# An FFN on rotated tiles: the order of the y and g work on VectorE and ScalarE

### What is the reference?

```python
def _act_quant(x):
    scale = 127.0 / jnp.clip(jnp.max(jnp.abs(x), axis=-1, keepdims=True), EPS)
    return jnp.clip(jnp.round(x * scale), -128.0, 127.0) / scale
...
# x (128, 32, 256) f32; weights (200, 32, 32); w1 (1024, 256); w2 (256, 1024)
y = jnp.einsum('bct,bcd->bdt', x, weights[conditions])
h = bitlinear(y, w1)             # rows of y rounded to 8 bits, w1 to -1, 0, 1
h = jax.nn.gelu(h)
return x + bitlinear(h, w2)      # rows of gelu(h) rounded to 8 bits, w2 to -1, 0, 1
```

### What was edited?

On VectorE, in every even step, the copy of the turned y, y_max, y_step and y_inv of the pair come ahead of the maximum of that tile's g, and the reciprocal of the g maximum follows right behind it. On ScalarE, the rounding of y moves from the odd step to the even step before it, and there stands behind the copy of the turned g. The operations and their sizes are the same. TensorE, GpSimd and the transfers keep their order.

```diff
--- before.py
+++ after.py
@@ -628,13 +628,13 @@
                 s = QUAD * i + k
                 if not isinstance(s, int) or s >= 4:
                     result(s - 4, k)
-                tile_max(s, k)
                 copy_pair(pair - 1, 1 - n)
                 pair_max(pair, n)
+                pair_h_scale(1 - n)
+                pair_step(pair, n)
+                pair_inv(pair, n)
+                tile_max(s, k)
                 tile_rec(s, k)
-                pair_step(pair, n)
-                pair_h_scale(1 - n)
-                pair_inv(pair, n)
 
             w_half = HK // 2 * D
 
@@ -766,9 +766,9 @@
             def step(i, k, stage1_n=None):
                 s = QUAD * i + k
                 gelu(s, k, 2 * i + k // 2)
+                copy_turned(s - 2, (k - 2) % RING)
                 if stage1_n is not None:
                     round_pair(2 * (i + 1) + stage1_n, stage1_n)
-                copy_turned(s - 2, (k - 2) % RING)
 
             def spread(pair, samples):
 
@@ -821,11 +821,13 @@
                                  ACT.Copy, bias=-HALF_OFFSET).then_inc(w2_ready, 1)
             round_pair(2, 0)
             copy_turned(0, 0)
-            step(0, 3, 1)
+            gelu(3, 3, 1)
+            round_pair(3, 1)
+            copy_turned(1, 1)
             with act.Fori(0, QUADS // 2 - 1) as i:
                 for quad in (2 * i + 1, 2 * i + 2):
                     for k in range(QUAD):
-                        step(quad, k, k // 2 if k % 2 == 1 else None)
+                        step(quad, k, k // 2 if k % 2 == 0 else None)
 
             for k in range(QUAD - 1):
                 step(QUADS - 1, k)
```

### What does the profiler show before the change?

How to read it: one execution, slowest core, us unless ns; L and a number is a source line. 1 busy time by engine, 2 the same in 40 slices (tenths; PEclk the granted TensorE clock), 3 DMA queues, 4 the chain that set the end, 5 groups by cost and what they waited for, 6 DMA issues and landing times.

```text
span 110.9 us, 2543 instructions
## 1 busy us (share of the span) xinstructions
PE 93.7 (84%) x685; PEld 64.2 (58%) x696; DVE 91.8 (83%) x214; ACT 85.8 (77%) x117; POOL 67.6 (61%) x121
## 2 busy tenths in 40 slices
PE   0864996597799999899989998999899996899870
PEld 0422862353676767676666666675757574667650
DVE  5369589999789898988988898989898989799950
ACT  4028389269789899888888979798989888899930
POOL 6578765284755565656474747474747474857860
PEclk9997699999999999999999999999999999999999
DMA  2998365662501712272125313631202020202025
GB/s 18 317 278 258 111 201 189 215 189 55 165 0 33 248 65 59 75 215 93 28 92 192 100 19 98 185 101 17 95 0 95 0 95 0 95 3 95 6 95 189
DMA packets 14427, 12.15 MB, mean 109 GB/s; under 512 B 4308, under 2 KB 13652, under 8 KB 14420
## 3 DMA queue, kind: packets, MB, share of 16 engines
q1 hardware_dynamic: 14020, 11.41, 33.7%
q0 software_dynamic: 400, 0.66, 2.1%
HBM read 7.34 MB, written 4.72 MB: 109 GB/s over the span
## 4 chain that ended last, share of the span: by engine, by line
PE 30%; DVE 23%; ACT 19%; issue 15%; DMA 5%; POOL 4%; SPq 1%; ACTq 0%; DVEq 0%; POOLq 0%
PE o_ps L426 8%; ACT g L757 8%; PE h_ps L388 8%; ACT g_t L764 6%; DVE y_max L550 6%; PE y_ps L368 6%; DVE g_max L574 5%; DMA w_in<-in_w 5%; DVE y_t L569 4%; POOL g_int L307 2%; ACT y_mag L748 2%; PE gt_ps L405 2%; DVE x_all L591 2%; PE yt_ps L346 1%; DVE y_step L555 1%
## 5 line engine op out<-in xcount | busy, mean ns | idle before, releaser
L574 DVE TENSOR_REDUCE g_max<-g 128x1 f32<-128x1024 f32 x31 | 37.6, 1213 | 4.0 <-ACT g L757 3.8
L757 ACT ACTIVATE g<-h_ps,h_scale 128x1024 f32<-128x1024 f32 x31 | 34.6, 1117 | 3.4 <-PE h_ps L388 3.4
L307 POOL TENSOR_SCALAR g_int<-g,g_inv 128x1024 int8<-128x1024 f32 x31 | 34.7, 1118 | 2.8
L764 ACT ACTIVATE g_t<-gt_ps 128x1024 bf16<-128x1024 int8 x30 | 30.7, 1024 | 3.4 <-PE gt_ps L405 3.4
L426 PE MATMUL o_ps<-w_t,g_t 128*128 128x256 bf16 x224 | 29.1, 273 | 1.9 <-DVE x_all L591 1.8
L388 PE MATMUL h_ps<-w_t,y_t 128*128 128x512 bf16 x113 | 29.3, 379 | 1.6 <-DVE y_t L569 0.8
L426 PEld LDWEIGHTS o_ps<-w_t,g_t 128*128 128x128 bf16 x224 | 21.1, 98 | 13.0 <-issue 4.5
L303 POOL TENSOR_SCALAR g_inv<-g_rec 128x1 f32<-128x1 f32 x31 | 7.7, 248 | 26.9 <-DVE g_rec L583 26.5
L368 PE MATMUL y_ps<-x_all,mix 128*128 (+1 forms) x64 | 18.3, 410 | 1.9 <-ACT mix L778 1.4
L748 ACT ACTIVATE y_mag<-y_ps,y_inv 128x256 f32<-128x256 f32 x32 | 13.4, 470 | 5.1 <-DVE y_inv L560 5.1
L591 DVE SCALAR_TENSOR_TENSOR x_all<-o_ps,o_scale,x_all 128x256 f32 (+1 forms) x28 | 13.5, 484 | 4.4 <-PE o_ps L426 1.5
(11 more groups left out here) (83 smaller groups left out, 72.5 us busy)
## 6 DMA issues: line engine op xcount, KB each, us to landing
out<-x_all SPq DMA_DIRECT2D x15, 256.0 KB, 2.2
x_all<-in_x SPq DMA_DIRECT2D x7, 512.0 KB, 3.8
w_in<-in_w SPq DMA_DIRECT2D x2, 512.0 KB, 4.5
w_in<-in_w SPq DMA_DIRECT2D x4, 256.0 KB, 3.1
x_all<-in_x SPq DMA_DIRECT2D x2, 256.0 KB, 4.8
mix_dram<-mix_samples SPq DMA_DIRECT2D x1, 512.0 KB, 3.4
mix<-mix_dram SPq DMA_DIRECT2D x24, 16.0 KB, 1.7
out<-x_all SPq DMA_DIRECT2D x2, 128.0 KB, 2.0
```

The lines of the kernel that those rows point to most:

```text
L307: nc.gpsimd.tensor_scalar(g_int[:, k, :], g[:, k, :], g_inv[:, k:k + 1], 1.0, ALU.mult, ALU.mult).then_inc(g_int_ready, 1)
L574: nc.vector.tensor_reduce(g_max[:, k:k + 1], g[:, k, :], AX.X, ALU.max, apply_absolute_value=True).then_inc(g_max_done, 1)
L757: nc.scalar.activation(g[:, k, :], h_ps[k % 2][:, :], ACT.Gelu_apprx_tanh, scale=h_scale[:, k:k + 1]).then_inc(g_ready, 1)
L764: nc.scalar.activation(g_t[:, k, :], turned[:, 0:H // 2].bitcast(I8), ACT.Copy).then_inc(g_t_ready, 1)
```

### How fast was the old version?

| | |
|---|---|
| time, median of 3 (lowest to highest) | 112.41 us (112.2 to 113.35) |
| the profiled execution | 112.69 us, span 110.9 us |
| PE busy | 93.7 us, 84% |
| DVE (VectorE) busy | 91.8 us, 83% |
| ACT (ScalarE) busy | 85.8 us, 77% |
| POOL (GpSimd) busy | 67.6 us, 61% |
| 48 to 96 us of the span, 48.00 us: PE, DVE, ACT busy | 44.91, 43.08, 42.31 us |
| VectorE, maximum of g of tile 2, start | 26.04 us |
| TensorE, mix product of pair 3, start and duration | 26.43 us, 1.08 us |
| TensorE, wait for y_mag ahead of the last quad, ending at 94.55 us | 1.28 us |

### What happened to the run time?

Change in run time: +3.5%.

The changed kernel takes 116.67 us (median, 116.34 to 116.84); the kernel before has a median of 112.59 us over four runs. The ratio is 1.0351 (95% interval 1.0289 to 1.0412): slower by 3.5%, where 111.2 us (109.9 to 112.8), 1% faster, was forecast. The profiled execution has a time of 116.84 us and a span of 115.1 us; before it was 112.69 and 110.9.

The account below looks back on a forecast made before the run. The prediction took one closed loop, even maximum to even maximum, 5.38 us per pair, as the bound. About 0.1 us per pair, 1.2 us over eleven pairs and in all, gave 112.4 to 111.2 us, range 109.9 to 112.8.

Parts of the forecast that it names:

- What bounds the kernel before: Paired stage: a closed loop from even maximum through y and ScalarE to the next even maximum, 5.38 us per pair.
- The new loop: Paired stage after the change: odd maximum, result, y_t, rounding of y, odd GELU, back to odd maximum; 5.30 us.
- The price of the loop, 5.30 us: Sum for the new loop per pair: 1.55 + 0.41 + 1.45 + 0.73 + 1.16 us.
- The gain of 0.1 us per pair, 1.2 us in all: Paired stage: 1.14 and 0.90 us leave the loop, 1.96 us of VectorE work enters; about 1.2 us over eleven pairs.
- The start: Around pair 3: VectorE loses its lead at the maximum, yet the next y_max starts some 0.5 us sooner.
- The end: Kernel end: TensorE's 1.28 us wait for y_mag nearly goes, but VectorE then limits; total gain stays about 1.2 us.
- The strongest way to a slower kernel: Even steps: VectorE idles before y_max, its product unfinished; beat 5.5 us, time 113.7 us; slower by over 1% given 0.17.

### Why was the prediction wrong?

**The main cause.** The kernel was forecast at 111.2 us and measured 116.67 us. It became 3.5% slower because VectorE's new order puts two small operations, h_scale and y_step (tensor_scalar, 128x2 f32, SBUF to SBUF), into the time in which GpSimd rounds the odd tile of g, and such an operation didn't run there until that rounding ended. h_scale took 0.52 us (median) in place of 0.22 us and ended 0.02 to 0.03 us behind GpSimd's rounding in every pair of the loop. It now lies on the loop that sets the beat, which became 5.66 us per pair in place of 5.42: 2.7 us over eleven pairs, of the 4.2 us by which the span grew. With y_max in PSUM, and nothing else different from the changed kernel, h_scale took 0.21 us, the beat 5.41 us and the kernel 113.3 us, 0.9984 times the kernel before; the same edit in the kernel before changed nothing (1.0004). With GpSimd's small operation o_scale put behind its rounding, so that the rounding ended some 0.3 us sooner, the beat was 5.43 us and the ratio 1.0035. With VectorE's new order alone, ScalarE's as before, the beat was 5.57 us and the ratio 1.027. Before the change y_step and h_scale ran at 60.77 to 61.06, between two roundings (58.48 to 59.60 and 61.69 on), so no row of the loop showed the wait (the timeline of the kernel before):

```profile
58.48 1.12 POOL L307 TENSOR_SCALAR g_int<-g,g_inv 128x1024 int8<-128x1024 f32 x1
...
60.77 0.17 DVE L555 TENSOR_SCALAR y_step<-y_max 128x2 f32<-128x2 f32 x1
60.84 0.22 DVE L563 TENSOR_SCALAR h_scale<-y_max,w_unit 128x2 f32<-128x2 f32 x1
...
61.69 1.12 POOL L307 TENSOR_SCALAR g_int<-g,g_inv 128x1024 int8<-128x1024 f32 x1
...
62.80 0.17 DVE L583 RECIPROCAL g_rec<-g_max 128x1 f32<-128x1 f32 x1
...
63.85 1.12 POOL L307 TENSOR_SCALAR g_int<-g,g_inv 128x1024 int8<-128x1024 f32 x1
```

The Trainium skill, page "SBUF — State Buffer", section "Who interferes with whom", says that VectorE and GpSimd share a pair of SBUF ports as an exclusive lock, that copies, casts and tensor_scalar of VectorE can take it in their two-port modes, and that the second to come waits until the whole instruction of the first is over. The waits above agree, 0.3 us at the median and 0.8 us once. No run here looks at the ports themselves; what the runs show is the wait, and that it goes away when the source lies in PSUM. Its page "VectorE: DVE Perf Modes", section "Mode 2×_2P — use both read ports for one tensor", ties that mode to a source and a destination in SBUF; the 0.21 us with the source in PSUM agrees.

**Step by step.**

*What bounds the kernel before* was right: the loop from even maximum over y and ScalarE to the next even maximum. The pair that was read takes 5.38 us; its neighbours take 5.45, and the average is 5.42 us.

*The new loop* was named rightly: the maximum of the odd tile's g, the scaled addition (result, x_all), the copy of the turned y (y_t), the row maximum of the next y (y_max), the small operations up to the inverse step (y_inv), ScalarE's rounding of y (y_mag), the odd GELU, and the odd maximum again. Its chain in the changed kernel is just that (the chain of waits: start us, us, what; "..." stands for rows left out). h_scale has 0.44 us in it, where it had 0.13 us in the chain of the kernel before:

```profile
59.55 1.23 DVE g_max L574
...
61.49 0.41 DVE y_t L569
61.90 0.66 DVE y_max L550
62.56 0.44 DVE h_scale L563
63.00 0.07 DVE y_step L555
...
63.10 0.18 DVE y_inv L560
...
63.67 0.47 ACT y_mag L748
64.14 1.01 ACT g L757
...
65.18 1.23 DVE g_max L574
```

*The price of the loop, 5.30 us,* was the step that failed; the loop measured 5.63 us in this pair. The prediction took y_t to the rounding of y as 1.45 us from a pair in which GpSimd was idle; in the new place it measured 63.30 - 61.49 = 1.81 us, of which h_scale's 0.31 us above its usual 0.22 is nearly all. The other terms held within 0.01 us: odd maximum to result 1.54, result to y_t 0.40, rounding to GELU 0.73, GELU to odd maximum 1.15 us. Durations read in the old place hold in the new one only if the neighbours are the same there, and the prediction looked at VectorE, ScalarE and TensorE alone, not at what GpSimd does at that moment. Rows of the kernel before held the answer: from the odd reciprocal (62.80) to the end of GpSimd's rounding (63.85 + 1.12 = 64.97) it is 2.17 us there, and from that reciprocal to h_scale in the new order 0.31 + 0.41 + 0.33 + 0.60 = 1.65 us, so h_scale had to come 0.5 us ahead of that end. In the changed kernel it came at 1.67 us (60.81 to 62.48).

*The gain of 0.1 us per pair, 1.2 us in all,* failed too. By the prediction's own terms it was 5.38 - 5.30 = 0.08 us per pair and 0.9 us over eleven pairs, and even without the wait it is not there. With y_max in PSUM the changed kernel's beats are 5.30, 5.40, 5.59 and 5.40 us in turn (y_inv starts at 60.56, 65.86, 71.26, 76.85 and 82.25), and over eleven pairs 5.41 on average. The 5.30 us loop is there, but two chains of nearly the same length lie beside it. One runs over TensorE (the chain of waits of that kernel, up to the end of the beat of 5.40 us from 65.86):

```profile
67.48 0.50 DVE x_all L591
...
68.12 1.03 PE o_ps L426 x8
69.15 0.22 PE yt_ps L346 x4
69.37 0.92 PE y_ps L368 x4
70.29 0.24 PE gt_ps L405 x4
...
70.55 0.04 ACT g_t L764
```

TensorE ends y at 69.37 + 0.92 = 70.29, and y_max starts at 70.33, 0.39 us behind y_t where it is 0.33 in the beat of 5.30. That is 0.06 of the 0.10 us between the two kinds of beat; ScalarE's copy of the turned g, which waited 0.65 us at 70.55, held nothing up, as the rounding of y behind it starts at 71.47, right after y_inv (71.26 + 0.17 = 71.43). The rest lies between y_inv and the rounding: 0.28 us from start to start where a beat of 5.40 begins (65.86 to 66.14) and 0.21 us in the pairs between. The kernel before alternates in the same way (0.27 and 0.20 us), and no run shows why. The other is the back edge of VectorE's loop: in every fourth pair the distance from the odd reciprocal to the next result, where VectorE's program jumps back to the start of its loop, is 0.60 us in place of 0.27 to 0.31 (the same kernel's timeline):

```profile
69.27 0.16 DVE L583 RECIPROCAL g_rec<-g_max 128x1 f32<-128x1 f32 x1
69.54 0.48 DVE L591 SCALAR_TENSOR_TENSOR x_all<-o_ps,o_scale,x_all 128x256 f32 x1
...
74.60 0.16 DVE L583 RECIPROCAL g_rec<-g_max 128x1 f32<-128x1 f32 x1
...
75.20 0.48 DVE L591 SCALAR_TENSOR_TENSOR x_all<-o_ps,o_scale,x_all 128x256 f32 x1 [0.44 <-issue]
```

Before the change the same back edge fell into VectorE's wait of about 0.36 us for the even GELU and cost nothing; the new order has no such wait.

*The start.* y_max of pair 4, the first of the loop, was forecast some 0.5 us sooner than the 32.94 us of the kernel before. With y_max in PSUM it came at 32.52 us, so that was about right; in the changed kernel itself it came at 33.03. There h_scale of pair 4 also waits longest (33.63 to 34.67 us, 0.82 us above the usual), and y_inv of pair 4 starts 0.9 us later than before. Some 0.6 us of that goes with TensorE's clock: the mean granted clock was 0.67 of full speed in 10 to 15 us in the profiled execution of the kernel before, and 0.66 in 20 to 25 us in that of the changed kernel, where VectorE waits 0.64 us for the turn of w2. The kernel before with y_max in PSUM had its low stretch in 20 to 25 us as well and stood at 34.45, 0.59 us later than before. VectorE's new order alone had no low stretch, the same long wait of h_scale (1.05 us) and stood at 34.19, 0.57 us sooner than the changed kernel. The old order had its low stretch early in one profile and late in the other, VectorE's new order late in one and nowhere in the other, so the place of the low stretch doesn't seem to follow from the order. With one profile of each kernel this is argued, not shown.

*The end.* TensorE's wait of 1.28 us for y_mag ahead of the last quad shrank to 0.18 us, as forecast, and VectorE limits instead: at y_inv of pair 15, the last of the loop, it has both maxima of the pair still to make, not one, and the stretch to the end of the span is 18.04 us against 17.44. This 0.6 us is a cost of the order and not of the wait: with y_max in PSUM the stretch is 18.05 us. The prediction named VectorE as the limit there but put no cost for it.

*The strongest way to a slower kernel* was placed at the wrong wait. It had VectorE idle ahead of y_max for want of the product; in 35 to 96 us the changed kernel's waits show no such row, and the lost time stands as busy time of h_scale. Its condition that TensorE's y can come late does hold a little without the wait: there y_max started 0.06 us later for it in a beat of 5.40 us.

### What carries over to other kernels?

Before moving small VectorE operations, lay GpSimd's timeline beside the new place: a tensor_scalar with two elements per partition took up to 1.04 us in place of 0.22 because GpSimd's 1.12 us operation was running. Such a wait isn't in the list of waits and adds to the busy time of the victim, so compare the spread of durations of one operation (219/524/1036 ns) and see what its end coincides with. And where other chains lie within 0.1 us of the new loop, shortening the old one is worth only the distance to them: here 5.42 to 5.41 us on average, not to 5.30.

### What did the runs show of the hardware?

The wait goes both ways, and a row of the kernel before shows it: GpSimd's g_inv, one column, took 1.03 us in place of 0.22 (as it did in this place in all six profiles), and ended (23.31) just behind VectorE's clipping of w2 (23.22), a tensor_scalar from SBUF to SBUF too.

```profile
22.01 1.21 DVE L617 TENSOR_SCALAR w_mag<-w_mag 128x2048 f32<-128x2048 f32 x1
...
22.28 1.03 POOL L303 TENSOR_SCALAR g_inv<-g_rec 128x1 f32<-128x1 f32 x1 [2.30 <-DVE g_rec L583]
```

Not all VectorE operations are held. While GpSimd rounded, the maximum of g took its usual 1.22 us (63.60 to 64.82, GpSimd 63.61 to 64.73, in the kernel with o_scale behind the rounding), the reciprocal of 128x2 from SBUF to SBUF its usual 0.17 us (65.86, GpSimd 64.95 to 66.07, in the changed kernel with y_max in PSUM), and h_scale and y_step from PSUM 0.21 and 0.16 us.
